# Scaling gathered rows six pairs ahead, widening the router products to 112 columns, and moving the rank products in an attention and expert kernel

**Trace summary.** The page is one execution under the profiler, slowest core; times in us unless marked ns, Lnnn a source line. Parts: engine busy times, 40 slices in busy tenths (PEclk is TensorE's granted clock), DMA queues, the critical chain, the costliest instruction groups (busy, mean ns, idle before and its releaser), DMA issues.

```text
span 179.6 us, 3920 instructions
## 1 busy us (share of the span) xinstructions
PE 141.1 (79%) x1012; PEld 120.3 (67%) x1012; DVE 117.7 (66%) x470; ACT 87.9 (49%) x230; POOL 90.4 (50%) x105
## 2 busy tenths in 40 slices
PE   7899799979949687686776777776787999996900
PEld 7797447769938566475664766666566899995900
DVE  7968098397464756657877466554746758966494
ACT  2771682764143545445555354553545556649100
POOL 7776941777777776004777733323232354653000
PEclk9975999999987999999999999999999999999995
DMA  5790014994254454333434433342443446001955
GB/s 162 204 191 5 5 5 94 298 335 135 59 163 119 111 173 120 84 96 84 144 98 134 131 99 113 86 131 65 90 128 92 127 151 209 23 22 44 330 181 175
DMA packets 19696, 22.53 MB, mean 125 GB/s; under 512 B 4629, under 2 KB 11593, under 8 KB 19676
## 3 DMA queue, kind: packets, MB, share of 16 engines
q1 hardware_dynamic: 16528, 16.97, 34.8%
q0 software_dynamic: 2272, 4.27, 8.3%
q10 hardware_dynamic: 876, 1.06, 1.7%
HBM read 19.10 MB, written 4.69 MB: 132 GB/s over the span
## 4 chain that ended last, share of the span: by engine, by line
PE 55%; DVE 25%; issue 9%; ACT 3%; DVEq 2%; DMA 2%; SPq 1%; ACTq 0%
PE bank L1167 24%; DVE xn L706 11%; PE bank L1181 6%; PE bank L1081 5%; DVE xg L620 4%; PE bank L970 2%; DMA x_sb<-in_L_attn_x_dram 2%; DVEq L706 2%; PE bank L976 2%; PE bank L1074 2%; PE bank L1075 2%; ACT prob L877 2%; DVE acc L775 2%; PE bank L983 2%; PE bank L1049 1%
## 5 line engine op out<-in xcount | busy, mean ns | idle before, releaser
L378 POOL DMA_INDIRECT ysel<-tmp,pidx x39 | 40.1, 1028 | 52.4 <-ACT tmp L930 36.3
L706 DVE TENSOR_SCALAR xn<-bank,minb,nmaxb 128x128 f32<-128x128 f32 x117 | 40.8, 404 | 38.8 <-PE bank L1167 38.7
L1167 PE MATMUL bank<-xgT,w1c 128*128 (+1 forms) x312 | 44.9, 288 | 4.5 <-ACT xgT L887 2.4
L1167 PEld LDWEIGHTS bank<-xgT,w1c 128*128 128x128 f32 x312 | 38.6, 195 | 9.9 <-issue 9.9
L1181 PE MATMUL bank<-W2s,xn 128*128 x312 | 41.5, 277 | 0.0
L1181 PEld LDWEIGHTS bank<-W2s,xn 128*128 128x128 f32 x312 | 38.4, 194 | 0.2 <-issue 0.2
L373 POOL DMA_INDIRECT xg<-zd,gidx x32 | 30.5, 953 | 15.6 <-issue 9.4
L901 ACT ACTIVATE xn<-bank,b1T 128x128 f32<-128x128 f32 x39 | 14.3, 367 | 34.6 <-PE bank L1167 34.6
L1081 PE MATMUL bank<-ident,xg 128*128 128x128 f32 x32 | 10.5, 328 | 19.5 <-DVE xg L620 18.9
L1081 PEld LDWEIGHTS bank<-ident,xg 128*128 128x128 f32 x32 | 4.5, 140 | 25.1 <-DVE xg L620 24.2
L887 ACT ACTIVATE xgT<-bank,cols 128x128 f32<-128x128 f32 x32 | 14.6, 456 | 12.4 <-PE bank L1081 12.4
(11 more groups left out here) (184 smaller groups left out, 199.2 us busy)
## 6 DMA issues: line engine op xcount, KB each, us to landing
w1c<-in_L_ffn_W_dram SPq DMA_DIRECT2D x39, 256.0 KB, 2.9
x_sb<-in_L_attn_x_dram SPq DMA_DIRECT2D x4, 256.0 KB, 3.6
zd<-in_L_attn_x_dram SPq DMA_DIRECT2D x1, 1024.0 KB, 8.8
xgT<-ysel SPq DMA_DIRECT2D x4, 256.0 KB, 5.2
xgT<-ysel ACTq DMA_DIRECT2D x4, 256.0 KB, 6.5
out_dram<-acc SPq DMA_DIRECT2D x3, 256.0 KB, 2.3
ysel<-tmp,pidx POOLq DMA_INDIRECT x39
xg<-zd,gidx POOLq DMA_INDIRECT x32, 3.1
```

What stands on the lines that cost most here:

```text
L378: g.indirect_dma_start(ysel[:, :], bass.IndirectOffsetOnAxis(ap=pidx[:, j:j + 1], axis=0), ys[:, j, :], None, bounds_check=K * N - 1, oob_ ...
L706: last = v_.tensor_scalar(hT[:, j % 4, c, :], h_ps[j % 3][:, c, :], minb[:, bias_of(j, c)], nmaxb[:, bias_of(j, c)], ALU.add, ALU.max)
L1167: last = t_.matmul(h_ps[j % 3][:, c, :] if c < FC - 1 else last_ps(j), w1c[:, j % 4, c * P:(c + 1) * P], xgT[:, bass.ds(window_of(j, known ...
```

**Starting point.**

- time, median of 3 runs: 181.72 us (178.8 to 184.29)
- the profiled execution: time, span: 181.41 us, 179.6 us
- busy: TensorE, VectorE, ScalarE, GpSimd: 79%, 66%, 49%, 50% of the span
- granted TensorE clock, mean: 0.959 of full speed
- chain that ended last: TensorE, VectorE, issue: 55%, 25%, 9% of the span
- chain by line: first layer L1167, relu L706, second layer L1181, turned windows L1081, scaled rows L620: 24%, 11%, 6%, 5%, 4%

**Task.**

```python
xn = _layernorm(x, axis=-1)
x = x + attn(xn) + ffn(xn)

# attn: q, k, v from a two-layer MLP, softmax over a band of 65 keys
h = jax.nn.relu(x @ nm_w1 + nm_b1)
m = h @ nm_w2 + nm_b2
q, k, v = m @ q_w + q_b, m @ k_w + k_b, m @ v_w + v_b
...
# ffn: B, S, H, F, E, K = (4, 512, 128, 512, 8, 2)
xn = (x - mu) * jax.lax.rsqrt(var + LN_EPS) * gamma + beta
probs = jax.nn.softmax(xn @ Wr + br, axis=-1)
scores, idx = jax.lax.top_k(probs, K)
full_e = jax.nn.relu(xn @ W1_e + b1_e) @ W2_e + b2_e      # each expert e
c = jnp.einsum('ef,efh->eh', jax.nn.relu(b1), W2) + b2
output = jnp.sum(scores[..., None] * (sel_full - c[idx] + c.sum(axis=0)), axis=2)
return residual + output
```

**Modification.** Six things are moved or altered. On VectorE, six windows instead of four are scaled ahead of the loop, and in the loop step j scales window j + 6 before its relu, where it scaled window j + 5 behind it. The score minima and the output bases of batches 0 and 1 alternate by batch. The router weights lie in a tile of 112 columns, zeros behind the 8 weights, and each logit product writes 112 columns, of which the later products overwrite all but 8. On TensorE, `logits(0)` goes ahead of the last turned rows, and both `ranks` and `starts` go ahead of `hidden(1)`. On ScalarE the eviction of the second turned batch goes behind the small biases and `hidden(0)`.

```diff
--- before.py
+++ after.py
@@ -44,6 +44,7 @@
     NOWHERE = float(1 << 20)
     WARMUP = 26
     WARMER = 4
+    WIDE = 112
     MID = N * K // 2
     LEAD = 4
     EARLY = 2
@@ -96,7 +97,7 @@
         fold = sb("fold", [H, 3, H])
         wr_sb = sb("wr_sb", [H, E])
         wg = sb("wg", [H, E])
-        wgc = sb("wgc", [H, E])
+        wgc = sb("wgc", [H, WIDE])
         br_bc = sb("br_bc", [P, E])
         vb_bc = sb("vb_bc", [P, H])
         vb_sb = sb("vb_sb", [P, H])
@@ -212,6 +213,7 @@
         h1_ps, k_ps, q_ps = bank[2], bank[7], bank[5]
         v_ps, v4_ps = [tiles(i) for i in (6, 5)], tiles(7)
         logit_ps = [bank[i][:, 0:HT * E].rearrange("p (t e) -> p t e", e=E) for i in (4, 7)]
+        wide_ps = [[bank[i][:, t * E:t * E + WIDE] for t in range(HT)] for i in (4, 7)]
         rank_ps = bank[6][:, 0:(NT + 2) * E].rearrange("p (t e) -> p t e", e=E)
         told_ps = bank[4][:, 0:NW]
         s_ps = [[bank[i][:, :].rearrange("p (t c) -> p t c", t=2) for i in two] for two in ((0, 1), (2, 3))]
@@ -384,6 +386,7 @@
 
             v_.memset(warm[:, :], 0.0).then_inc(warm_ok, 1)
             v_.memset(ones[:, :], 1.0).then_inc(warm_ok, 1)
+            v_.memset(wgc[:, :], 0.0).then_inc(warm_ok, 1)
             v_.memset(csum[:, :], 0.0).then_inc(zeros_ok, 1)
             v_.memset(ones_f[:, :], 1.0)
             v_.memset(one8[:, :], 1.0)
@@ -620,12 +623,12 @@
                 v_.tensor_scalar(xg[:, w, 0:H], xg[:, w, 0:H], xg[:, w, RSC:RSC + 1], xg[:, w, RSH:RSH + 1],
                                  ALU.mult, ALU.add).then_inc(zg_ok, 1)
 
-            maxima(0)
-            maxima(1)
-            for b in range(EARLY):
-                for t in range(TB * b, TB * b + TB):
-                    last = based(t)
-                last.then_inc(base_dve, 1)
+            for b in range(HB):
+                maxima(b)
+                if b < EARLY:
+                    for t in range(TB * b, TB * b + TB):
+                        last = based(t)
+                    last.then_inc(base_dve, 1)
             take_values(0)
             v_.tensor_copy(didxp[:, E - 1:E - 1 + NW], didx[:, :])
             then(v_.tensor_scalar(kth[:, :], didx[:, :], 1, None, ALU.bitwise_and))
@@ -639,7 +642,8 @@
             scaled_rows(1)
             probs_turned(1)
             scaled_rows(2)
-            scaled_rows(3)
+            for w in range(3, LEAD + 2):
+                scaled_rows(w)
             attended(0)
 
             def pair_rows(step):
@@ -732,12 +736,11 @@
             attended(1)
             relu_step(1)
             gate_step(0)
-            scaled_rows(LEAD)
             for j in range(NP):
+                if j + LEAD + 2 < NW:
+                    scaled_rows(j + LEAD + 2)
                 if j + 2 < NP:
                     relu_step(j + 2)
-                if j + LEAD + 1 < NW:
-                    scaled_rows(j + LEAD + 1)
                 if j < NT - HT:
                     last = based(HT + j)
                     if j % TB == TB - 1:
@@ -817,7 +820,8 @@
 
             def wg_centered():
                 act.wait_ge(wgc_t, 1)
-                a_.activation(wgc[:, :], wgc_ps, ACT.Copy).then_inc(wgc_ok, 1)
+                act.wait_ge(warm_ok, 3)
+                a_.activation(wgc[:, 0:E], wgc_ps, ACT.Copy).then_inc(wgc_ok, 1)
 
             rows_turned(0)
             act.wait_ge(cols_t, 1)
@@ -839,7 +843,6 @@
             normed(1)
             act.wait_ge(zeros_ok, 2)
             xn_turned(0)
-            xn_turned(1)
             act.wait_ge(kqb_t, 1)
             act.wait_ge(cols_ok, 2)
             a_.activation(kqb[:, 0:1], kqb_ps[:, 0:1], ACT.Identity, bias=cols[:, KB:KB + 1])
@@ -849,6 +852,7 @@
             a_.activation(qbs[:, :], kqb[:, 1:2], ACT.Copy, scale=LESS).then_inc(kqb_ok, 1)
             a_.activation(vb_sb[:, :], vb_ps, ACT.Copy).then_inc(vb_ok, 1)
             act.wait_ge(kqb_ok, 2)
+            xn_turned(1)
             act.wait_ge(brow_t, 1)
             a_.activation(b1T[:, :], brow_ps, ACT.Copy)
             a_.activation(rb1[:, :], brow_ps, ACT.Relu).then_inc(rb1_ok, 1)
@@ -961,13 +965,14 @@
                 last.then_inc(xn_t, 1)
 
             def logits(b):
+
                 pe.wait_ge(xr_act, b + 1)
                 if b == 0:
                     pe.wait_ge(wgc_ok, 1)
                 if b == HB:
                     pe.wait_ge(w2T_ok, 1)
                 for i in range(TB):
-                    last = t_.matmul(logit_ps[b // HB][:, TB * (b % HB) + i, :], xT[:, b, i * P:(i + 1) * P], wgc[:, :], start=True, stop=True)
+                    last = t_.matmul(wide_ps[b // HB][TB * (b % HB) + i], xT[:, b, i * P:(i + 1) * P], wgc[:, :], start=True, stop=True)
                 last.then_inc(logit_t, 1)
 
             def hidden(b):
@@ -1098,10 +1103,10 @@
             t_.matmul(wgc_ps, center[:, :], wg[:, :], start=True, stop=True).then_inc(wgc_t, 1)
             pe.wait_ge(w2_in, 16)
             t_.transpose(w2T_ps, w2_sb[:, :], ident[:, :]).then_inc(w2T_t, 1)
+            logits(0)
             turn_rows(3)
             pe.wait_ge(rows_in, 64)
             t_.transpose(cols_ps, rows[:, :], ident[0:NR, 0:NR]).then_inc(cols_t, 1)
-            logits(0)
             logits(1)
             pe.wait_ge(w2T_ok, 1)
             pe.wait_ge(wkqv_in, 48)
@@ -1119,13 +1124,13 @@
             pe.wait_ge(w1_in, 16)
             hidden(0)
             turn_xn(1)
+            ranks(0)
+            ranks(1)
             pe.wait_ge(brows_in, 16)
             t_.transpose(brow_ps, brows[:, :], ident[0:E * FC, 0:E * FC]).then_inc(brow_t, 1)
-            ranks(0)
+            starts()
             hidden(1)
-            ranks(1)
             keys(0)
-            starts()
             queries(0)
             turn_xn(2)
             keys(1)
```

**After the run.** New time over old: 0.7905, so faster.

The kernel after takes 141.63 us (median of 4 runs, 141.51 to 143.38) against 181.08 us for the kernel before, which was timed again beside it (178.8 to 184.29). The ratio is 0.7905, with an interval of 0.7807 to 0.8003: 39 us faster. The forecast was 157.5 us, with a range down to 153; against the same 181.08 us the gain is 1.7 times the forecast one (39.5 and 23.6 us).

What follows compares the result with a forecast made beforehand. It took a circle of waits between TensorE and VectorE, neither full, to bound the expert loop. 181.7 - 22 (loop) - 3 (front) = 157 us; it predicted 157.5 us, 8 times in 10 between 153 and 163.

Steps and rivals of the forecast that it cites:

- The circle: Expert loop, about 28 of 39 steps: first layer, relu, window scaling and turning wait in turn, 3.09 us a step; change cuts it.
- What the step becomes: Expert loop while windows are turned: a step falls from 3.09 to 2.3 us, saving 22 us over 28 steps.
- The front: Before the expert loop: two smaller gains, from clock and ranks, counted together as 3 us, not 5.
- a clock that no longer falls: Before the loop: wider logit products may lift the slower clock, where batch 0's first-layer product took 1.91 against 1.10 us.
- earlier ranks: Before the loop: ranks come about 3 us earlier, where VectorE stood idle 4.52 us for them.
- The argument that TensorE is full there: Before the loop: TensorE is nearly full until the loop starts, so gains there count 3 us, not 5.
- The slower way: Expert loop: VectorE, before each gather ahead of the relu, waits for GpSimd, over 3.1 us a step, about 186 us; slower 0.02.

**Why the direction was right and the size wrong.**

**The main cause.** In the old order VectorE scaled the window that TensorE wanted next only behind the relu of the newest first layer. TensorE stood each step before the turned window, and a step took 3.09 us. With the windows scaled earlier in VectorE's order the step takes 1.89 us, TensorE's own work. Moving the scaled rows alone, on the kernel before, brought its time from about 180 to 148.99 us (ratio 0.828) and the loop from 95.8 to 62.5 us; putting only them back, on the kernel after, brought the loop back to 95.4 us and the time to 176.70 us. So 33 of the 38 us of span are shown to come from this move.

**The circle: right.** The prediction named the circle of first layer, relu, scaled row and turned window, its 28 steps and its 3.09 us, and that the change cuts it. The two runs above show it.

**What the step becomes: the term that failed.** The prediction took 2.3 us for the new step, from TensorE's busy 14.68 us and VectorE's 13.79 us in 20 us of the old loop, divided by 6.5 steps: 2.27 and 2.13 us a step. The new step measured 1.89 us, and that is nearly the whole miss: 28 x (3.09 - 1.89) = 34 us, not 22. Over all 28 steps, from the first layer of step 2 to that of step 30, the mean is 2.02 us now against 3.17 us before, 32 us in all. Neither quotient was a floor, each for its own reason; and 6.5 was itself too many, since some steps in those 20 us take longer than 3.09 us and six of them last 19.57 us. By whole steps (busy us of TensorE's products, its weight loads, VectorE, ScalarE, GpSimd; then clock, DMA share, GB/s): six steps of the kernel before, the 20 us of it that follow, at 3.09 us a step, and three steps of the kernel after.

```profile
79.47:99.04 19.57, 14.25 (x103) 12.00 (x103) 14.30 (x45) 9.97 (x25) 12.66 (x12) 1.00 0.40 114
100.00:120.00 20.00, 15.33 (x112) 12.88 (x110) 12.12 (x40) 10.42 (x27) 7.85 (x8) 1.00 0.38 108
84.44:90.12 5.68, 5.68 (x53) 5.68 (x52) 5.57 (x20) 4.45 (x13) 4.16 (x6) 1.00 0.68 189
```

- TensorE's busy time in a loop with waits, 14.25 / 6 = 2.38 us a step, holds what an instruction takes when it stands alone. The turned window is 0.33 us after a wait and 0.11 us back to back; the eight first-layer products 1.17 us after a wait and 0.89 us back to back. The weight loads beside them were the better measure in the same row: 12.00 / 6 = 2.00 us a step, and in the new loop, 1.89 us a step, they are busy without a gap. The Trainium skill says so on its page "Perfetto Trace Analysis", section "Identifying the Most-Contended Engine": matmul busy time is a poor measure of the headroom, and the busy share of the weight loads, or the share of peak arithmetic, is to be used instead. The trace agrees on that, 2.00 against 1.89 us; the section's reason, that pipelined instructions look smaller in a trace, does not fit here, where the products looked larger, 2.38 us.
- The trace of the kernel before also held the floor itself. Its last steps turn no window, and TensorE does not wait in them; there, in the chain, first and second layer follow one another in 0.89 us each (start us, length us, engine and line; L1167 is the first layer, L1181 the second):

```profile
147.72 0.89 PE bank L1167 x8
148.62 0.89 PE bank L1181 x8
149.51 0.89 PE bank L1167 x8
```

- VectorE's 2.13 us came from a stretch with heavier steps than the rest: four additions of 0.68 to 0.69 us over four tiles at once fall into it, 0.46 us a step over six steps. In the next 20 us there is none, and VectorE is busy 12.12 us, 1.87 us a step; later in the new loop it is busy 19.43 us in about 10.5 steps, 1.85 us each. Where those additions fall, VectorE does set the pace for some steps: first layers at 60.64 and 76.51 us are eight steps apart, 1.98 us each.

**The front: right in kind, a little small.** Forecast were 3 us from a clock that no longer falls and from earlier ranks; step 0 starts 4.8 us earlier. Both parts are real. With narrow products again, in an execution of 149.12 us, the granted clock was 0.50 between 9 and 18 us, which is the lower of its two levels, 1.2 GHz, and step 0 started 5.4 us later; the five profiled kernels with wide products show 1.00 there, the three with narrow ones 0.50 between 14 and 18 us. The Trainium skill, page "TensorE: Matmul & The Clock Gate", Part 1, has the same two levels, set by how busy the array has been. The trace adds that TensorE counted as busy 5.00 of 5.00 us with the thin products, and the clock was low all the same. With the ranks alone put back, step 0 started 2.7 us later. The argument that TensorE is full there, and so that earlier ranks help little, was wrong: with the ranks late TensorE waits 0.41 and 0.55 us for the inverted list, its clock is 0.76 on average between 23 and 30 us, and a 1.02 us product takes 2.06 us. Together 5.4 and 2.7 us are more than the front's 4.8 us, so the two parts do not simply add; how they overlap is not shown. Neither the order of the score minima nor that on ScalarE was tried alone.

**The slower way.** That VectorE would stand before late gathers did not come: in the kernel after the last gather is issued at 66.5 us, the last row is scaled at 99.3 us, and VectorE never stood idle in front of a scaled row.

**How much of the change was needed.** The kernel before scaled window j + 5 in step j, behind the relu. From the first layer of step 4 to the product of the constants, the loop then took 83.3 us. The same distance with the row ahead of the relu gave 56.1 us; window j + 6 behind the relu gave 54.3 us, and ahead of it, as in the change, 53.0 us. So swapping the row and the relu opens the circle by itself, as does one step of distance, and the change has both; what the second of them adds is 1.3 to 3.2 us in this part of the loop, read from one profile of each kernel, and 1.8 to 3.5 us in the medians.

**What to carry to other kernels.**

When two engines wait for one another in a circle and neither is full, look for the link that does not depend on the newest result, here a row scaled behind a relu it has nothing to do with, and move it earlier in its engine's order. The first place earlier, ahead of that relu, gave 27 of 30 us here; each further place gave less. For the step that is left, do not divide busy time by steps of the waiting loop: look for steps in the same trace where instructions stand back to back (0.89 and 0.89 us here), or take TensorE's weight loads, and for VectorE a stretch with the usual steps; and count the steps in a stretch by their starts. A gap of half a microsecond in the front can cost more than its length when the clock is low behind it. It need not: in the kernel before one gap of 0.39 us before the same products left the clock at 1.00.

**What was not expected of the hardware.**

A low clock can cost more than the waits that it follows. With the ranks late, TensorE waited about 1 us in two gaps and step 0 came 2.7 us later; that the gaps brought the low clock about is likely but not shown alone. And products of 8 columns, which filled TensorE's records without a gap, ran at a clock of 0.50, while with products of 112 columns it stayed at 1.00 and the pair of first-layer records fell from 1.91 to 1.10 us.
